# Scores and phases of a token-mixing layer as 64-row products, one bank for each half of the tokens

## The diff under test

The scores of a sequence are now two sets of 64-row products, one set for each half: half 0 uses rows 0 to 63 of the array and writes bank 6, half 1 uses rows 64 to 127 and writes bank 7. A bank now holds both key tiles of one half (384 columns), where it held one key tile of both halves (512 or 256 columns). The queries have no zeros and are split by one copy and one subtraction over 128 partitions. The first phase products of keys and queries use 64-row weights in one tile and alternate. On TensorE, the scores of a sequence are issued in one piece at the place of the former early piece, after a wait for both banks; on VectorE the four mask operations keep their places. Two zeroing copies and three fills at the start are gone.

```diff
-    6: [("scores0_early", 2), ("scores1_early", 2), ("expert0", 3), ...
-    7: [("scores0_late", 2), ("scores1_late", 2), ("expert1", 3), ...
+    6: [("scores0_h0", 2), ("scores1_h0", 2), ("expert0", 3), ...
+    7: [("scores0_h1", 2), ("scores1_h1", 2), ("expert1", 3), ...
...
-        query_hi, query_lo = (sb(f"query_{part}", [P, 2, HALF], fp32r) for part in ("hi", "lo"))
+        query_hi, query_lo = (sb(f"query_{part}", [P, HALF], fp32r) for part in ("hi", "lo"))
...
-                for half in range(2):
-                    V.tensor_copy(query_hi[rows[half], half, :], feature["q"][rows[half], :])\
-                        .then_inc(feature_hi_ready, 1)
-                for half in range(2):
-                    dve.wait_ge(feature_hi_ready, 3 * g + half + 2)
-                    V.tensor_tensor(query_lo[rows[half], half, :], feature["q"][rows[half], :],
-                                    query_hi[rows[half], half, :].bitcast(fp32), ALU.subtract)\
-                        .then_inc(feature_ready, 1)
+                V.tensor_copy(query_hi[:, :], feature["q"][:, :]).then_inc(feature_hi_ready, 1)
+                dve.wait_ge(feature_hi_ready, 2 * g + 2)
+                V.tensor_tensor(query_lo[:, :], feature["q"][:, :], query_hi[:, :].bitcast(fp32), ALU.subtract)\
+                    .then_inc(feature_ready, 1)
...
+                def mask_scores(seq, half):
...
+                    V.tensor_tensor(attn[:, seq, half, :], bank[b][:, 0:3 * P], mask[:, :], ALU.mult)\
+                        .then_inc(free[b], 1)
...
                 if attend:
-                    mask_scores(0, "early")
+                    mask_scores(0, 0)
...
                     norm_apply(eng, 1, i - LAG_FEATURES)
...
                 if attend:
-                    mask_scores(0, "late")
-                    mask_scores(1, "early")
-                    mask_scores(1, "late")
+                    mask_scores(0, 1)
+                    mask_scores(1, 0)
+                    mask_scores(1, 1)
...
+                def scores(seq):
...
+                    for job in jobs:
+                        wait_free(eng, job, i)
                     products = ((key_hi, query_hi), (key_hi, query_lo), (key_lo, query_hi))
+                    last = {}
+                    for part in range(2):
+                        first = seq * SEQ + part * P
+                        n = (seq + 1) * SEQ - first
+                        for m, (key, query) in enumerate(products):
+                            for half, job in enumerate(jobs):
+                                rows = slice(half * D, (half + 1) * D)
+                                last[job] = T.matmul(bank[BANK_OF[job]][:, part * SEQ:part * SEQ + n],
+                                                     key[rows, first:first + P], query[rows, first:first + n],
+                                                     start=(m == 0), stop=(m == 2))
...
+                def phases():
...
+                    for half in range(2):
+                        for n, s in enumerate("kq"):
+                            rows = slice(n * D, (n + 1) * D)
+                            last[s] = T.matmul(bank[BANK_OF[f"phase_{s}"]][half * D:(half + 1) * D, :],
+                                               phase_w[rows, :], hidden[rows, half * HALF:(half + 1) * HALF],
+                                               start=True, stop=True)
...
                     windows(0)
-                    scores(0, "early")
+                    scores(0)
                     up(0, 1)
                     windows(1)
-                    scores(0, "late")
                     up(2, 3)
-                    scores(1, "early")
+                    scores(1)
                     windows(2)
...
                     token_to_channel(normed[1], "attn_in1", i)
...
-                scores(1, "late")
                 if attend:
                     retrieve()
...
-                    by_halves("phase_k", lambda k: phase_k_w[:, :], lambda k: hidden[:, :], i)
-                    by_halves("phase_q", lambda k: phase_q_w[:, :], lambda k: hidden[:, :], i)
+                phases()
```

More of the change, by code:

```diff
@@ L60 @@
         ("phase_q", 1)],
-    6: [("scores0_early", 2), ("scores1_early", 2), ("expert0", 3), ("expert2", 3), ("expert4", 3), ("expert6", 3)],
-    7: [("scores0_late", 2), ("scores1_late", 2), ("expert1", 3), ("expert3", 3), ("expert5", 3), ("expert7", 3)],
+    6: [("scores0_h0", 2), ("scores1_h0", 2), ("expert0", 3), ("expert2", 3), ("expert4", 3), ("expert6", 3)],
+    7: [("scores0_h1", 2), ("scores1_h1", 2), ("expert1", 3), ("expert3", 3), ("expert5", 3), ("expert7", 3)],
 }
@@ L133, in build @@
         down_lo = sb("down_lo", [P, 2, EXPERTS * D], fp32r)
-        phase_k_w = sb("phase_k_w", [P, D])
-        phase_q_w = sb("phase_q_w", [P, D])
+        phase_w = sb("phase_w", [P, D])
         gate_w = sb("gate_w", [P, 2, QUADRANT])
@@ L216, in build @@
         warm = sb("warm", [P, 1])
-        zero = sb("zero", [P, 1])
         bank = [ctx.enter_context(nc.psum_tensor(f"bank{b}", [P, 512], fp32)) for b in range(8)]
@@ L230, in build @@
         s_ident = sem("s_ident")
-        s_query_zero = sem("s_query_zero")
         s_zero = sem("s_zero")
@@ L267, in build @@
         LN_STEPS, SOFT_STEPS, ADD_STEPS, SETUP_STEPS = 8, 7, 8, 11
-        ZEROED, CONSTS_EARLY, CONSTS, FEATURE_LOADS, FFN_LOADS = 6, 6, 8, 21, 25
+        ZEROED, CONSTS_EARLY, CONSTS, FEATURE_LOADS, FFN_LOADS = 4, 5, 7, 21, 25
         block = ctx.enter_context(nc.Block())
@@ L310, in wait_taken, with count @@
             eng.wait_ge(free[BANK_OF[job]], jobs_before(job, i, groups) + 1)
+        def count(eng, n):
+            if not isinstance(n, int):
+                eng.compute_val(n)
         def tiles_of(ap, g):
@@ L346, in _ @@
             for c in (0, PHASES):
-                feature_loads += [(phase_k_w[0:D, c:c + PHASES], kw2), (phase_q_w[D:P, c:c + PHASES], qw2)]
+                feature_loads += [(phase_w[0:D, c:c + PHASES], kw2), (phase_w[D:P, c:c + PHASES], qw2)]
             feature_loads += [(hidden_b[0:D, :], column(kb1)), (hidden_b[D:P, :], column(qb1)),
@@ L388, in _ @@
                             pattern=[[-1, P]], channel_multiplier=1).then_inc(s_ident, 1)
-            for ap in (v_raw[:, :], phase_k_w[:, :], phase_q_w[:, :], gate_w[:, :, :], gate_b[:, :], down_b_raw):
+            for ap in (v_raw[:, :], gate_w[:, :, :], gate_b[:, :], down_b_raw):
                 G.memset(ap, 0.0).then_inc(s_zero, 1)
@@ L399, in _ @@
             G.memset(minus_half[:, :], -0.5).then_inc(s_const, 1)
-            G.memset(zero[:, :], 0.0).then_inc(s_const, 1)
             G.iota(norm, pattern=[[PHASES, 3 * P]], base=PHASES, channel_multiplier=0,
@@ L459, in body @@
                 if runs(i, LAG_FEATURES):
-                    eng.wait_ge(feature_hi_ready, 3 * (i - LAG_FEATURES) + 1)
+                    eng.wait_ge(feature_hi_ready, 2 * (i - LAG_FEATURES) + 1)
                     G.tensor_tensor(key_lo[:, :], feature["k"][:, :], key_hi[:, :].bitcast(fp32), ALU.subtract)\
@@ L672, in _ @@
             dve.wait_ge(s_row_const, 12)
-            for query in (query_hi, query_lo):
-                V.tensor_copy(query[:, :, :], over_last(zero[:, :].broadcast_to([P, 2]), HALF)).then_inc(s_query_zero, 1)
-            dve.wait_ge(s_query_zero, 2)
             def split_feature_weights():
@@ L706, in split_features @@
                 dve.wait_ge(sine_ready, 2 * g + 2)
-                rows = [slice(half * D, (half + 1) * D) for half in range(2)]
-                for half in range(2):
-                    V.tensor_copy(query_hi[rows[half], half, :], feature["q"][rows[half], :])\
-                        .then_inc(feature_hi_ready, 1)
-                for half in range(2):
-                    dve.wait_ge(feature_hi_ready, 3 * g + half + 2)
-                    V.tensor_tensor(query_lo[rows[half], half, :], feature["q"][rows[half], :],
-                                    query_hi[rows[half], half, :].bitcast(fp32), ALU.subtract)\
-                        .then_inc(feature_ready, 1)
+                V.tensor_copy(query_hi[:, :], feature["q"][:, :]).then_inc(feature_hi_ready, 1)
+                dve.wait_ge(feature_hi_ready, 2 * g + 2)
+                V.tensor_tensor(query_lo[:, :], feature["q"][:, :], query_hi[:, :].bitcast(fp32), ALU.subtract)\
+                    .then_inc(feature_ready, 1)
             def norm_centre(eng, s, g):
@@ L762, in picks @@
                             expert(eng, t, i)
-                def mask_scores(seq, part):
-                    cols, at = (SEQ, 0) if part == "early" else (P, SEQ)
-                    job = f"scores{seq}_{part}"
+                def mask_scores(seq, half):
+                    job = f"scores{seq}_h{half}"
                     b = BANK_OF[job]
                     wait_full(eng, job, i)
[L770 to L773, removed]
+                    V.tensor_tensor(attn[:, seq, half, :], bank[b][:, 0:3 * P], mask[:, :], ALU.mult)\
```

(40 more changed lines are left out.)

## The program it belongs to

```python
# 1: each token gathers 9 neighbouring rows of emb and multiplies them with W (a convolution)
h = einsum('btkh,ohk->bto', emb[clip(x + offsets)], W) + b            # 64 channels
# 2: attention by phases, on layernorm(h)
key_phase   = tanh(tanh(x @ kw1.T + kb1) @ kw2.T + kb2) * PI          # 32 phases
query_phase = tanh(tanh(x @ qw1.T + qb1) @ qw2.T + qb2) * PI
value       = x @ vw.T + vb
mem_real, mem_imag = cumsum(cos(key_phase) * value), cumsum(sin(key_phase) * value)
retrieved = sum(mem_real * cos(query_phase) + mem_imag * sin(query_phase)) / sqrt(position * 32)
# 3: top-1 of 8 experts, on layernorm(h)
H = gelu(x @ W1 + b1);  probs = softmax(H @ Wg + bg);  e = argmax(probs)
h = h + probs[e] * (H @ Wd[e] + bd[e])
```

## Baseline

| what | before |
|---|---|
| median time of three runs | 665.26 us (664.68 to 666.9) |
| span of the profiled execution | 661.4 us |
| granted TensorE clock, mean | 0.988 of full |
| TensorE busy | 577.5 us (87%) |
| VectorE busy | 561.0 us (85%) |
| GpSimd busy | 442.8 us (67%) |
| ScalarE busy | 360.0 us (54%) |
| one round in the steady state (GpSimd's `rstd` at 383.47, then at 421.22 us) | 37.75 us |
| score products in the timeline: starts of 512 columns apart, of 256 columns apart | 0.23 us, 0.12 us |

### Profiler output for the unedited kernel

How to read it: one execution, slowest core, us unless ns; L and a number is a source line. 1 busy time by engine, 2 the same in 40 slices (tenths; PEclk the granted TensorE clock), 3 DMA queues, 4 the chain that set the end, 5 groups by cost and what they waited for, 6 DMA issues and landing times.

```text
span 661.4 us, 10684 instructions
## 1 busy us (share of the span) xinstructions
PE 577.5 (87%) x3268; PEld 395.7 (60%) x3268; DVE 561.0 (85%) x1064; ACT 360.0 (54%) x595; POOL 442.8 (67%) x436
## 2 busy tenths in 40 slices
PE   3777799998999999898999999899999989887865
PEld 2445375756757575666757475676657566555544
DVE  3266789999999999999899999999998999997872
ACT  1545684755646475664647475564647566454230
POOL 6464536769586876859587776958687680917356
PEclk9999999999999999999999999999999999998898
DMA  5741313040323214031322304032231400000000
GB/s 153 207 144 29 116 43 103 17 113 30 87 72 85 74 25 134 0 104 54 87 71 58 100 16 118 25 87 71 71 88 32 127 3 14 1 16 1 16 17 16
DMA packets 32889, 43.42 MB, mean 66 GB/s; under 512 B 24423, under 2 KB 24679, under 8 KB 32871
## 3 DMA queue, kind: packets, MB, share of 16 engines
q0 software_dynamic: 10240, 37.76, 19.9%
q1 hardware_dynamic: 22630, 5.43, 3.5%
HBM read 38.98 MB, written 4.19 MB: 65 GB/s over the span
## 4 chain that ended last, share of the span: by engine, by line
POOL 31%; PE 25%; issue 20%; DVE 19%; ACT 3%; DMA 2%; POOLq 1%; DVEq 0%
POOL window L419 15%; PE bank L1002 5%; POOL add L446 4%; POOL add L448 4%; DVE scaled L736 4%; POOL rstd L435 3%; PE bank L1050 3%; PE bank L972 3%; PE bank L948 3%; PE bank L982 2%; DVE normed L739 2%; POOL key_lo L461 2%; DVE normed L738 2%; PE bank L1091 2%; DVE query_lo L713 2%
## 5 line engine op out<-in xcount | busy, mean ns | idle before, releaser
L419 POOL DMA_INDIRECT window<-in_emb,start x128 | 140.7, 1100 | 41.7 <-issue 39.7
L1002 PE MATMUL bank<-down_hi,act_hi 128*128 128x512 f32 x256 | 108.7, 425 | 22.8 <-DVE picked L751 22.2
L435 POOL TENSOR_TENSOR rstd<-variance,minus_half 128x8 f32<-128x8 f32 x32 | 53.9, 1686 | 96.7 <-DVE variance L730 96.7
L501 ACT ACTIVATE window_t<-bank 128x512 f32<-128x512 f32 (+1 forms) x156 | 87.4, 594 | 33.5 <-PE bank L972 33.4
L1002 PE MATMUL bank<-down_hi,act_lo 128*128 128x512 f32 x256 | 101.9, 398 | 0.0
L1002 PE MATMUL bank<-down_lo,act_hi 128*128 128x512 f32 x256 | 101.7, 397 | 0.0
L972 PE MATMUL bank<-ident,window 128*128 128x128 f32 (+1 forms) x640 | 93.3, 279 | 6.7 <-DMA window<-in_emb,start 3.7
L751 DVE TENSOR_TENSOR picked<-bank,weight 128x512 f32<-128x512 f32 x128 | 86.7, 688 | 12.5 <-PE bank L1002 7.8
L446 POOL TENSOR_TENSOR add<-picked 128x512 f32<-128x512 f32 x64 | 88.4, 1381 | 7.9 <-DVE picked L751 7.9
L972 PEld LDWEIGHTS bank<-ident,window 128*128 128x128 f32 (+1 forms) x640 | 75.8, 144 | 21.7 <-DMA window<-in_emb,start 4.4
L1002 PEld LDWEIGHTS bank<-down_hi,act_hi 128*128 128x128 f32 x256 | 48.5, 190 | 53.0 <-issue 38.4
(11 more groups left out here) (148 smaller groups left out, 1165.7 us busy)
## 6 DMA issues: line engine op xcount, KB each, us to landing
out_h<-result SPq DMA_DIRECT2D x16, 256.0 KB
window<-in_emb,start POOLq DMA_INDIRECT x128, 3.9
picked<-in_wd SPq DMA_DIRECT2D x2, 256.0 KB
picked<-in_bd SPq DMA_DIRECT2D x16, 2.0 KB
picked<-in_conv_w SPq DMA_DIRECT2D x1, 144.0 KB
conv_wt<-in_conv_w SPq DMA_DIRECT2D x1, 128.0 KB
picked<-in_w SPq DMA_DIRECT2D x2, 64.0 KB
x_rows<-in_x SPq DMA_DIRECT2D x1, 64.0 KB, 1.9
```

The costliest lines, as they stand in the source:

```text
L419: eng.indirect_dma_start(out=window[:, t, 0:WINDOW], out_offset=None, in_=emb, in_offset=bass.IndirectOffsetOnAxis(ap=start8[:, t:t + 1], ...
L435: G.tensor_tensor(rstd[s][:, :], variance[s][:, :], minus_half[:, :], ALU.pow)\
L501: S.activation(window_t[0:rows, k, half * HALF:(half + 1) * HALF], bank[BANK_OF[job]][0:rows, :], ACT.Copy).then_inc(free[BANK_OF[job]], 1)
L1002: last = T.matmul(bank[b][:, :], a[:, k, cols], w[:, k, :], start=(k == 0 and n == 0), stop=(k == 1 and n == 2))
```

## A guess before measuring

GpSimd was taken to bound the stretch to the first `rstd`, VectorE and TensorE together the other. +0.8 - 0.56, about +0.3 us over some 14 rounds, gave +4 us, less 1 us at the start: 668 us, range 652 to 680.

## Timing with the edit

New time over old: 1.0214, so slower.

The changed kernel took 680.2 us (median of 4 runs, 677.31 to 682.66) against 664.97 us for the kernel before (the three runs of its page and a fourth): 1.0214 of it, 95% interval 1.0178 to 1.0251. Slower, as forecast, but by 15 us, not 3; the time lies 0.2 us above the upper end of the range.

The account below looks back on a forecast made before the run.

Parts of the forecast that it names:

- the side: Whole kernel's time against the kernel before: slower 0.52, within 0.3% 0.15, faster 0.33.
- The wait and the order behind it: TensorE, first to second `rstd`: scores, windows and transposes behind the second mask add about 1.5 us, net +0.8 a round.
- The gain on the other side: Second `rstd` to next first, where GpSimd sets the end: less VectorE work gains at most 0.56 us, perhaps slightly more.
- The net of both at full clock: Steady rounds: +0.8 - 0.56, about +0.3 us a round, over some 14 rounds +4 us.
- The start: Start of the kernel, before the rounds: 1 us less.
- The rival that VectorE sets the round: VectorE, not GpSimd, sets the round: 2.3 us saved in most rounds, 640 us; no own chance, faster overall 0.33.

## Looking back

### Why the forecast had the side and not the size

The forecast was slower, 668 us, with 652 to 680 as the range; measured were 680.2 us against 664.97. Below, a round runs from one `rstd` of GpSimd (a step of the layernorm) to the same one of the next round; a second `rstd` splits it into two stretches, and eleven such rounds are steady.

- **The main cause.** The second mask frees the bank that the second sequence's scores need, and on VectorE it stands behind the layernorm's last steps. TensorE, which works in program order, therefore stood idle for 2.45 us a round, and in 8 of 11 rounds its granted clock was then lower: 0.50 for some 3.4 us in the round looked at closely. With that mask moved ahead of the layernorm's last steps and nothing else altered, the changed kernel took 645.15 us, 0.9684 of the kernel before, with the clock at 1.00 in all eleven rounds. With a mask of the kernel before moved to the same late place, and no 64-row products at all, it took 703.51 us.
- **The wait and the order behind it: right, and too small by a third.** The forecast put the second sequence's scores, the window transposes and the transposes of `normed` behind the mask and gave that +0.8 us a round, after slack. Rounds with a full clock show 23.09 us from the first `rstd` to the second, against 21.91: +1.2 us.
- **The gain on the other side: half of its size.** For the query split in one piece the forecast allowed 0.56 us, GpSimd's wait for VectorE, "perhaps a little more". Measured from the second `rstd` to the next first: 15.84 to 14.69 us, so 1.15. The second half came from GpSimd's own adds: the 128x256 ones that stand ahead of the first `rstd` took 1.08 and 1.27 us before, 0.73 and 0.72 after (0.9 us less, of which small delays elsewhere took some 0.3 back). The forecast kept 2.3 us for the one-piece subtraction, as for one of the two pieces; it took 0.69 us, since it is over before GpSimd's own subtraction starts. With the split put back in two pieces, the kernel with the early mask took 663.77 instead of 645.15 us.
- **The net of both at full clock: nearly zero, where +0.3 us was forecast.** A full-clock round takes 37.78 us after, 37.75 before. So the reason given for the steady rounds being slower would not have made them slower by itself. That the side came out as forecast is owed to the clock and to a later start, and neither stood in the sum as a loss: the side was in good part luck.
- **The step that failed: the clock was left out of the sum.** The forecast saw that TensorE would wait longer and counted the wait alone. The idle time also costs what follows: rounds in which the clock falls take 38.86 to 39.29 us, the first 40.44. With the idle time filled by 18 transposes whose output nobody reads, the second sequence's scores came as late as ever (5.82 us after `rstd`), the clock did not fall, the steady rounds took about 37.80 us, and the kernel took 671.44 us. Some 9 of the 15 us were the clock; in the eleven rounds alone it was 12.0 of 12.5 us. The Trainium skill, page "TensorE: Matmul & The Clock Gate", section "HAM oscillation — how this bites in real kernels", describes this: waits between bursts of matmuls put the clock back to half, and the next burst runs cold. The trace agrees in kind, with 0.50 behind a wait of 2.45 us, where the waits in that section's example, for DMA, are about 3 to 5 us; behind the waits of up to 1.45 us in the full rounds of the kernel before, the clock stayed at 1.00.
- **The start: wrong sign.** 1 us less was forecast. In the profiled executions the first full round starts 7.3 us later; 4.1 us of this stand already at the first `rstd` of all, and the profiled executions of three variants of the changed kernel (mask forward, idle time filled, split in two) were only 1.6 to 1.8 us later there, so part of that is scatter. The other 3.2 us come after it: the first round with scores took 28.87 us at a mean clock of 0.88, against 26.19 us at 1.00 before and 24.94 us at 1.00 with the mask moved forward. So the filling rounds pay for the late mask, too.
- **The rival that VectorE sets the round: its gain was there, behind the wait.** It gave 640 us, for about 2.3 us a round. With the late mask out of the way the rounds fell by 1.6 us, to 36.17, and the time to 645 us. Of the 1.6 us, 1.15 are the gain above, which came as much from GpSimd's shorter adds as from the wait for VectorE; 0.4 us lie in the other stretch, and no run takes them apart. The late mask's wait and the clock took all of it back.

### What to carry to other kernels

When a job moves to another buffer, ask not only how long its products take but which reader frees that buffer, and where the reader stands in its own engine's program; a consumer behind a slow chain turns a shorter job into a wait for everything queued behind it. Count an idle stretch on TensorE twice: the wait, and the half clock that may follow, as it did here behind most waits of 2.45 us. Before a change that saves work is given up for a loss, look for one wait that ate the saving: here one line moved turned 2.1% slower into 3.2% faster.

### What the runs showed of the hardware

- Two 64-partition subtractions of 512 columns took 4.05 to 4.61 us on VectorE while GpSimd's subtraction (`key_lo`) and adds ran, and 1.40 us where GpSimd only issued gathers. One over 128 partitions took 0.69 us beside a gather, and 1.64 us at the start of the changed kernel, beside `key_lo`. GpSimd's adds suffered as well, 1.07 to 1.27 us instead of 0.72. The Trainium skill, page "GPSIMD Engine Reference", section "1. Specifications", has the two engines share their SBUF interfaces, with contention where VectorE has two SBUF inputs; the trace agrees, and the pair took about three times as long as without the meeting.
- The two halves' score products appear in pairs, a pair of 256 columns every 0.12 us (366.10, 366.22), and from the first of a sequence's 12 products to the next job's start it is 0.83 us (365.91 to 366.74). The kernel before needed 0.23 us for the work of such a pair, one product of 512 columns. The gain in TensorE time was there; in the changed kernel it stood behind the wait.
- The clock fell in 8 of 11 steady rounds of the changed kernel and in 9 of 11 of the kernel before with a late mask, though in the changed kernel the wait ahead of it was alike in each round (2.46 us in a round that kept the clock, 2.45 in the next, that lost it). With the mask early and the split in two pieces it fell in 3 of 11, with a wait of about 1.8 us in every round. Why some rounds are spared isn't settled.
